# The feed-forward rounds of a two-stage pipeline: the statistics of a superstrip emitted ahead of the next quantising chunk

## The diff under test

The order of the calls in the four rounds of a pass. With S for a superstrip and its statistics, Q for a quantising chunk and T for its transposes and matmuls, the order Q0, Q1 S0 T0, Q2 S1 T1, Q3 S2 T2, S3 T3 becomes Q0, S0 Q1 T0, S1 Q2 T1, S2 Q3 T2, S3 T3. No instruction is added, removed or altered.

```diff
@@ -1071,19 +1071,14 @@
         tok_sc = [None] * 4
         tq2s = {}
         tmm2_last = None
-        for k in range(4):
-            if t >= 1:
-                tq2s[k] = emit_chunkSV(t - 1, k)
-            if t < NT and k >= 1:
+        for k in range(5):
+            if t < NT and 1 <= k:
                 th2_tok = emit_superstrip(t, k - 1)
                 tok_sc[k - 1] = emit_stat_chunk(t, k - 1, th2_tok)
-            if t >= 1 and k >= 1:
+            if t >= 1 and k < 4:
+                tq2s[k] = emit_chunkSV(t - 1, k)
+            if t >= 1 and 1 <= k:
                 tmm2_last = emit_chunkT(t - 1, k - 1, tq2s[k - 1])
-        if t < NT:
-            th2_tok = emit_superstrip(t, 3)
-            tok_sc[3] = emit_stat_chunk(t, 3, th2_tok)
-        if t >= 1:
-            tmm2_last = emit_chunkT(t - 1, 3, tq2s[3])
         if t < NT:
             Sst[t] = emit_stats(t, tok_sc)
         if t >= 1:
```

## The computation

```python
# x: (4, 4096, 1024) f32
x = _layernorm(x + attn(x))     # layernorm, W_in, two gated convolutions, W_out, residual
x = _layernorm(x + ffn(x))

def activation_quant(x):
    scale = 127.0 / jnp.clip(jnp.max(jnp.abs(x), axis=-1, keepdims=True), EPS_Q, None)
    return jnp.clip(jnp.round(x * scale), -128, 127) / scale
def bitlinear(x, norm_w, w):
    x_norm = rmsnorm(x, norm_w)
    return jnp.einsum('bsd,hd->bsh', activation_quant(x_norm), weight_quant(w))
def ffn(x):                      # 1024 -> 4096 -> 1024
    h = bitlinear(x, norm1_w, w1)
    h = act_scale * jnp.square(jax.nn.relu(h)) + act_bias
    return bitlinear(h, norm2_w, w2)
```

## Where the time went without the edit

| | us |
|---|---|
| median of 3 runs (lowest, highest) | 3123.69 (3123.23, 3127.59) |
| the profiled execution, its own time | 3133.84 |
| its span, core 6, the slowest | 3132.3 |
| busy in the span: VectorE (DVE) | 1522.7 (49%) |
| busy: TensorE matmul (PE) | 1385.8 (44%) |
| busy: ScalarE (ACT) | 786.8 (25%) |

### One profiled run, no edit

One profiled execution on the slowest core, in us unless ns is written; L12 is line 12 of the kernel. 1 busy time (PEld: TensorE's weight loads), 2 busy tenths in 40 slices (PEclk: granted clock), 3 DMA queues, 4 the chain that ended last, 5 costly groups with the idle time before them and its releaser, 6 DMA issues.

```text
span 3132.3 us, 19530 instructions; the slowest of 8 cores (3104.8 to 3132.3 us)
## 1 busy us (share of the span) xinstructions
PE 1385.8 (44%) x4188; PEld 431.1 (14%) x4270; DVE 1522.7 (49%) x1611; ACT 786.8 (25%) x1164; POOL 71.2 (2%) x128
## 2 busy tenths in 40 slices
PE   0666566666656610000024445544344544444453
PEld 0122122222212100000001111111111111111110
DVE  2223434333343434556025566665556666565664
ACT  0010111111111000000004444444444444444442
POOL 0000000000000011101000000000000000000000
PEclk9877777777877755555556666666676666576775
DMA  3410000000000035778830001100100110100111
GB/s 79 146 35 0 11 21 10 11 20 11 20 11 14 7 125 187 205 254 279 175 69 14 23 18 26 24 24 24 24 24 18 27 24 23 24 23 18 24 24 27
DMA packets 203438, 166.45 MB, mean 53 GB/s; under 512 B 173625, under 2 KB 178490, under 8 KB 199227
## 3 DMA queue, kind: packets, MB, share of 16 engines
q1 hardware_dynamic: 186716, 82.34, 10.3%
q0 software_dynamic: 16608, 82.85, 8.7%
HBM read 100.09 MB, written 29.36 MB: 41 GB/s over the span
## 4 chain that ended last, share of the span: by engine, by line
DVE 34%; issue 14%; PEldq 13%; DMA 13%; SPq 10%; ACT 9%; PEld 4%; DVEq 2%; ACTq 1%; POOLq 0%
PEldq L175 13%; DVE g2s L882 8%; DMA wqf<-w 7%; SPq L1009 6%; DVE Pb L656 5%; ACT d2s L875 2%; DMA xq2Tc<-xq2o 2%; DVE f2s L872 2%; DVE xq2o L888 2%; SPq L830 1%; SPq L837 1%; DVE wqb L804 1%; DVE st_mu L510 1%; DVE d2s L885 1%; DVEq L175 1%
## 5 line engine op out<-in xcount | busy, mean ns | idle before, releaser
L980 PE MATMUL pj<-wq1T,xq1T 128*128 128x512 bf16 x1003 | 314.8, 442 | 479.3 <-DMA xq1T<-xq 411.6
L1018 PE MATMUL yc<-wq2T,xq2Tc 128*128 128x512 bf16 x1004 | 380.3, 498 | 323.4 <-DMA xq2Tc<-xq2o 308.5
L882 DVE SCALAR_TENSOR_TENSOR g2s<-d2s,g2s 128x1024 bf16<-128x1024 bf16 x288 | 353.0, 1226 | 37.2 <-issue 3.8
L980 PEld LDWEIGHTS pj<-wq1T,xq1T 128*128 128x128 bf16 x1024 | 99.3, 105 | 705.6 <-issue 642.9
L1018 PEld LDWEIGHTS yc<-wq2T,xq2Tc 128*128 128x128 bf16 x1024 | 111.3, 113 | 582.4 <-issue 554.0
L1038 DVE TENSOR_TENSOR t2f<-t2f,nw2r 128x1024 f32<-128x1024 f32 x64 | 78.4, 1225 | 169.4 <-ACTq L175 162.8
L934 ACT ACTIVATE t<-xp 128x1024 f32<-128x1024 bf16 x16 | 16.9, 1056 | 557.4 <-PEq L175 485.7
L598 PE MATMUL pj<-Wg,xnT 128*128 128x512 bf16 x279 | 110.2, 561 | 75.4 <-DVEq L175 74.6
L598 PE MATMUL yc<-Wg,xnT 128*128 128x512 bf16 x562 | 135.5, 380 | 3.7 <-issue 0.2
L665 PE MATMUL pj<-Pb,s_winv 128*128 128x512 bf16 x193 | 95.7, 565 | 89.3 <-DVEq L175 88.8
L779 PE MATMUL ps_g<-wtot,s_ones_sq_f 128*128 128x1 f32 x4 | 1.1, 347 | 294.5 <-DVEq L175 294.5
(11 more groups left out here) (181 smaller groups left out, 2018.7 us busy)
## 6 DMA issues: line engine op xcount, KB each, us to landing
wqf<-w POOLq DMA_DIRECT2D x64, 512.0 KB, 4.2
wqf<-w POOLq DMA_DIRECT2D x16, 2048.0 KB, 12.0
wf<-W_in SPq DMA_DIRECT2D x8, 1536.0 KB, 7.2
xr<-x_own POOLq DMA_DIRECT2D x16, 512.0 KB, 4.0
sc_wq<-wqb SPq DMA_DIRECT2D x32, 256.0 KB, 2.4
sc_wq<-wqb SPq DMA_DIRECT2D x8, 1024.0 KB, 4.9
xq2Tc<-xq2o SPq DMA_TRANSPOSE x512, 2.3
out<-outb SPq DMA_DIRECT2D x16, 512.0 KB, 2.8
```

Of the source, the lines that this page charges most:

```text
L882: tn = sch.op("vector", (lambda lv: lambda e: e.scalar_tensor_tensor(gbuf[:, 0:width], dbuf[:, 0:width], 0.5 + lv, gbuf[:, 0:width], OP.is ...
L980: (lambda ss, dc, h: lambda e: e.matmul(pshalf("pj", h), xq1T[:, dc * 128:(dc + 1) * 128], wq1T[dc][:, ss * 1024 + h * 512: ss * 1024 + (h ...
L1018: (lambda k, q, oc, kb: lambda e: e.matmul(pshalf("yc1", oc), xq2Tc[kb][:, q * 128:(q + 1) * 128], wq2Tc[k * 8 + q][:, oc * 512:(oc + 1) * ...
```

## On the chip

Slower: a run takes 7.5% more time than it did.

| | before | after |
|---|---|---|
| median, us (lowest, highest; 8 runs each) | 3126.66 (3123.23, 3131.14) | 3360.27 (3355.61, 3367.22) |
| ratio, 95% interval | | 1.0747 (1.0735 to 1.076) |
| the profiled execution, its own time | 3133.84 | 3358.54 |
| its span, slowest core | 3132.3 (core 6) | 3357.0 (core 4) |
| granted TensorE clock, median of a die's cores, share of full speed | 0.687, 0.687 | 0.668, 0.669 |

The account below looks back on a forecast made before the run. VectorE, in order and with waits, was taken to set the last stage's pace. Pair 3 14.1 us later plus 1 us makes 15 us a pass, over 15 passes +225, or 3349; with a few us for TensorE's clock, 3352 us, range 3325 to 3388.

Parts of the forecast that it names:

- The chain through the other engines: Last stage, chunk 2's end over transposes, second product's and superstrip 3's matmuls to the Relu: 19.4 us, 5.0 more to the pair.
- Chunk 2 is the one that counts: In the pass worked through, chunk 2 ends at 2298.9 instead of 2284.8, so pair 3 starts at 2323.3 instead of 2309.2.
- Fifteen passes at 15 us, 225 us: Loss over the 15 passes with both kinds of work, 15 us each: +225 us, or 3349; first and last unchanged.
- its two terms: Per pass: pair 3 starts 14.1 us later, and chunk 3's transposes and matmuls, ending about with the statistics, add 1 us.
- The order on VectorE and ScalarE: On both engines statistics pair k-1 moves ahead of quantising chunk k, which then stands behind the wait it filled before.
- The other side, 3008 us: The 7.7 us wait before pair 3 vanishes, superstrips releasing their Relu sooner; 15 passes give 3008 us; chance of faster 0.02.
- "A few us" for TensorE's lower clock: TensorE, waiting more between bursts, may lose some matmul time at the lower clock: a few us in all.
- The 90.7 us a pass: Last stage: a pass of four rounds per token tile repeats every 90.7 us, from (3122.6 - 1762.4) / 15.

## Afterwards

### Why the prediction was right

The measured cause: in three rounds of a pass the new order exchanges a superstrip and its statistics (two VectorE instructions, the pair) with the quantising chunk of the tile before, so that the chunk stands behind a pair that has to wait for TensorE, on engines that work in order. In the kernel before, this wait was filled by that chunk. VectorE's busy time is 1522.7 us in both kernels, and its idle time before the pairs and before the evacuation grew by 191.2 and 31.4 us (gaps of 0.2 to 0.3 us at the same instructions counted in), 222.6 of the 224.7 us by which the profiled span grew; the timed medians differ by 233.6. The exchange that puts the third chunk behind a pair cost 6.5% when it was made alone.

- **The chain through the other engines does not move.** The prediction took 19.4 us, from one pass, from the end of a chunk over its transposes, the second product's matmuls and the next superstrip's matmuls to that superstrip's Relu. Over all passes it is 19.9, 20.9 and 20.2 us before (chunks 0, 1 and 2) and 19.7, 19.9 and 19.9 after. Right.
- **Chunk 2 is the one that counts.** The prediction worked the pass through and had chunk 2 end 49.3 us after chunk 0's start and pair 3 start at 73.7; the kernel after shows 49.4 and 74.8 in one pass, 48.7 and 73.6 on average. Two long waits then follow one another: chunk 0 to superstrip 1, pair 1, chunk 2 to superstrip 3, pair 3. Before, chunk 2 did not hang on superstrip 1. With the exchange made only in this round the kernel took 3320.88 us, ratio 1.0649, against 1.0747 for all three; in the round of chunk 1 alone it took 3147.82 us, ratio 1.0101. So the loss is not shared evenly: it matters whether an exchange joins two chains. The exchange of chunk 3 was not run alone; that 6.5 and 1.0 sum to the whole 7.5% does not show it to be free, since what the other two exchanges add to chunk 2's is a later chunk 3, with its wait before the evacuation, and no later pair 3.
- **Fifteen passes at 15 us, 225 us.** Passes grew by 14.8 us (92.2 to 107.0), the first by 16.8, and the two profiled spans differ by 224.7. The timed medians differ by 233.6; the profiled execution of before was itself 7 us above the median of its kernel. The sum is right, its two terms less so, and their errors cancel: pair 3 was to come 14.1 us later and comes 13.2 later on average, and the second product's last matmuls were to add 1 us before the evacuation and add 2.1; the stretch from the evacuation to the next chunk 0 is 0.5 us shorter.
- **The order on VectorE and ScalarE.** The prediction named both and worked the sum with VectorE's. ScalarE's alone is nearly enough: with the VectorE order put back and the ScalarE order left as changed, the kernel still took 3325.94 us, ratio 1.0667. A chunk begins on ScalarE, behind the blocked Relu, and most of the idle time went from before the pairs (330.4 to 82.5 us) to before the chunks (50.4 to 275.8 us). VectorE's alone was not measured: by the dependencies in the listing the two engines would wait for each other for ever. The Trainium skill, "PSUM — Partial Sum Buffer", section "Engine vs sequencer instructions", says that the queues of ScalarE and VectorE are strictly first in, first out. By that rule a blocked instruction holds back every later one of its engine, and this case's traces agree: in one pass VectorE waited 8.32 us for an instruction that ScalarE held behind the Relu.
- **The other side, 3008 us, needed the chain to be shorter than a chunk and a pair together (13.6 us).** It is 20 us plus 5 us of ScalarE. With the superstrip's matmuls placed ahead of the previous chunk's second product, so that they no longer waited for its transposes, the wait before the pairs fell from 330.4 to 47.9 us and the time to 3182.73 us, ratio 1.0212. So the wait was the chain's (the clock, which rose too in that run, is taken up in the next point); even then the kernel does not pass the one before, since the last chunk's transposes and matmuls end the pass.
- **"A few us" for TensorE's lower clock.** The prediction gave this term without working it out. The granted clock fell from 0.687 to 0.669 and a second-product matmul went from 498 to 559 ns. The Trainium skill, "TensorE: Matmul & The Clock Gate", section "HAM oscillation — how this bites in real kernels", describes matmul bursts that start at the lower level again after each wait for a DMA. The trace of after agrees: in one pass seven single matmuls between transposes were at 0.50 granted (1.2 GHz), 0.58 us each, the nine behind them at 0.55, 3.79 us, and only the 16 behind those at 1.00 (2.4 GHz), 3.87 us. But the chain on which these matmuls lie is no longer than before, 19.7 to 19.9 us against 19.9 to 20.9, so the clock is a consequence here and not the cause, and the term was about nothing. Two runs bear this out: the exchange in chunk 2's round alone cost 6.5% with the mean matmul of the second product at 494 ns, and with the superstrips' matmuls moved early the loss was only 2.1% with that matmul at 529 ns.
- **One number in it was loose.** The 90.7 us a pass includes the last interval of 69.4 us, which has no superstrips; the others are 92.2. The sum did not use it.

A size was missed in an experiment: for the exchange in chunk 1's round alone 43 to 68 us were forecast and 32 measured. Chunk 2's chain took 18.2 us instead of 20.2, and in one pass 1.5 of these 2.0 us are matmuls at the upper level of the clock.

### What to carry to other kernels

When independent work is moved behind an instruction that waits on another engine, work through one pass of each in-order engine and ask what filled that wait before; that the busy time stays equal says nothing about the loss. Check every engine on which the moved work has a part, since one blocked instruction at its head is enough. The dear exchange is the one that puts two chains through the other engines in series, and it can cost nearly all of what several exchanges cost together.

### What the runs showed of the hardware

A delay can raise TensorE's granted clock and so pay back part of itself. An exchange that started chunk 1 6.5 us later moved later bursts together: in one pass TensorE was then busy for 11.3 of 12.7 us and was granted 1.00 throughout. In the kernel before it was busy for 2.2 of the 5.2 us ahead of the last bursts, and was granted 0.64 and 0.89 in them. The chain over these bursts took 18.2 us on average instead of 20.2, 1.5 us of it in the matmuls of that pass, and the loss was 32 us instead of at least 43. The clock was 1.00 there in all 15 passes, and the one pass of the kernel before in which it was 1.00 had a chain of 17.8 us.
